# Graph-attention layers written out straight, with the row term taken from an extra projected column and spread over the partitions through DRAM

### Which function is being tuned?

```python
h = relu(layernorm(x))                       # x: 6144 x 128, adj: 6144 x 6144
x = x + softmax(where(adj > 0, h @ W0 @ inp.T, -big) / 0.07) @ inp
for W, a, elu_out in ((W1, a1, False), (W2, a2, True), (W3, a3, False)):
    h = relu(layernorm(x))
    Wh = h @ W
    s = Wh @ a[:128]                         # one value for each query row: the row term
    d = Wh @ a[128:]                         # one value for each key
    e = leaky_relu(s[:, None] + d[None, :], 0.2)
    o = softmax(where(adj > 0, e, -9e15), axis=1) @ Wh
    x = x + (elu(o) if elu_out else o)
```

### What was edited?

The row term as a 130th column, a turn, a store and a broadcast.

Before, R was made on TensorE: the vector `va1` (the layer's weights times the first half of `a`), repeated over 128 columns, was multiplied with each half of the transposed block, 384 columns wide, and ScalarE copied the result to R. Now the same vector is the last column of `WX`, so that the projection gives the row term as a column, one value per partition. ScalarE copies the six columns of a block to `s_col`, TensorE turns them into six rows of 128, ScalarE copies these to `s_row`, and SyncE stores them in DRAM and loads them back on all partitions into R. The loops over the blocks of the factored path are written out as Python loops, so slices have fixed places, and `hold` increments its extra semaphore only where a count is a register. The parts of the diff left out are the new arguments, semaphore names, one more wait in the general path and the DRAM tensor `s_scr` of shape (LAYERS, BLOCKS_G, 1, WG).

```diff
...
@@ -120,8 +120,9 @@
         part_max = h_blk[:, 0:WA]
         max_c = sb("max_c", [P, SUB_A], F32)
         identF = sb("identF", [P, P], F32)
-        WX = sb("WX", [P, LAYERS, E], F32)
-        va1 = sb("va1", [P, LAYERS], F32)
+        WX = sb("WX", [P, LAYERS, E + 1], F32)
+        s_col = sb("s_col", [P, 2, SUB_G], F32)
+        s_row = sb("s_row", [P, P], F32)
         sum_b = sb("sum_b", [P, D], F32)
         stats = sb("stats", [P, SUB_G, 6], F32)
         mv = sb("mv", [P, SLOTS, SUB_G, 2], F32)
...
@@ -203,7 +204,8 @@


             engine.wait_ge(semaphore, count)
-            engine.sem_inc(idle, 1)
+            if not isinstance(count, int):
+                engine.sem_inc(idle, 1)

         def g_slot(b):

@@ -284,15 +286,31 @@
                     mask_scr.rearrange("(q h) s p w -> q s p h w", h=2)[ds(q, 1), s].rearrange(
                         "o p h w -> p (o h) w")).then_inc(mask_in[s % 2], 16)

+            def spread_row(l, q):
+
+                n = l * BLOCKS_G + q
+                sp.wait_ge(s_out, n + 1)
+                sp.dma_start(s_scr[l, q].rearrange("o (c p) -> c (o p)", p=P), s_row[0:SUB_G, :]
+                             ).then_inc(s_stored, 16)
+                sp.wait_ge(s_stored, 16 * (n + 1))
+                if n >= 1:
+                    sp.wait_ge(s_taken, 16 * n)
+                sp.dma_start(R_of[l][:, q * WG:(q + 1) * WG], s_scr[l, q].to_broadcast([P, WG])
+                             ).then_inc(s_taken, 16)
+
             def factored(l):
                 sp.sem_inc(x_mask_in, 16 * BLOCKS_X * SAVES)
-                with sp.Fori(0, BLOCKS_G - 1) as q:
+                for q in range(BLOCKS_G - 1):
                     load_mask(l, q, 2)
                     load_mask(l, q, 3)
+                    if q >= 1 and l + 1 < LAYERS:
+                        spread_row(l + 1, q - 1)
                     load_mask(l, q + 1, 0)
                     load_mask(l, q + 1, 1)
                 load_mask(l, BLOCKS_G - 1, 2)
                 load_mask(l, BLOCKS_G - 1, 3)
+                if l + 1 < LAYERS:
+                    spread_row(l + 1, BLOCKS_G - 2)

             def general(l):
                 for s in mask_in:
@@ -307,11 +325,16 @@
                             dma = sp.dma_start(maskx[:, s * SAVE:(s + 1) * SAVE, :],
                                                src[:, :, c * QUERIES:(c + 1) * QUERIES])
                             dma.then_inc(x_mask_in, 16)
+                if l + 1 < LAYERS:
+                    for q in range(BLOCKS_G - 1):
+                        spread_row(l + 1, q)

             sp.wait_ge(scores_ready, BLOCKS_A * PAIRS)
             for l in range(LAYERS):
                 load_mask(l, 0, 0)
                 load_mask(l, 0, 1)
+                for q in range(0 if l == 0 else BLOCKS_G - 1, BLOCKS_G):
+                    spread_row(l, q)
                 either_path(sp, l, general, factored)
             early = (BLOCKS_G - 1) * SUB_G
             sp.wait_ge(x_done, LAYERS * BLOCKS_G - 1)
@@ -352,17 +375,21 @@
                                           h[:, c * D:(c + 1) * D], identF[:, :])
                     mm.then_inc(tr_ready, 1)

-            def project(l, q, hT, banks=4):
+            def project(l, q, hT):

                 for i in range(2):
                     pe.wait_ge(hT_ready, 2 * ((l + 1) * BLOCKS_G + q) + i + 1)
                     half = hT[:, i * WA:(i + 1) * WA]
                     for c in range(3):
-                        mm = pe.matmul(bank(6 + i, 512)[:, c * E:(c + 1) * E], half[:, c * P:(c + 1) * P],
+                        mm = pe.matmul(bank(6 + i, 512)[:, c * (E + 1):(c + 1) * (E + 1)], half[:, c * P:(c + 1) * P],
                                        WX[:, l, :], start=True, stop=True)
                     mm.then_inc(wh_ready, 1)
-                    pe.matmul(bank(banks + i, WA), va1[:, l:l + 1].to_broadcast([P, P]), half,
-                              start=True, stop=True).then_inc(s_ready, 1)
+
+            def turn_s(l, q, at=4):
+
+                n = l * BLOCKS_G + q
+                pe.wait_ge(s_ready, 2 * n + 2)
+                pe.transpose(ps[0:SUB_G, at * 512:at * 512 + P], s_col[:, q % 2, :], identF[:, :]).then_inc(s_turned, 1)

             def g_rows(q):

@@ -459,8 +486,10 @@
                 for q in range(BLOCKS_G):
                     if q >= 1:
                         pe.wait_ge(wh_taken, 2 * (l * BLOCKS_G + q))
-                        pe.wait_ge(s_taken, 2 * (l * BLOCKS_G + q))
-                    project(l, q, hT[:, q * WG:(q + 1) * WG], 2)
+                    project(l, q, hT[:, q * WG:(q + 1) * WG])
+                    if l * BLOCKS_G + q >= 1:
+                        pe.wait_ge(s_out, l * BLOCKS_G + q)
+                    turn_s(l, q, 2)
                     if q + LEAD < BLOCKS_G:
                         turn_block(l, q + LEAD)

@@ -500,16 +529,19 @@
                                 transposes(l + 2, last, h_blk[:, :])
                             if j == 28:
                                 project(l + 1, last, hT_blk)
+                            if j == 31:
+                                turn_s(l + 1, last)
                         sums(q, s, j)

                 block_g(0, 0, None)
                 block_g(1, 1, 0)
-                with pe.Fori(1, BLOCKS_G // 2) as qq:
+                for qq in range(1, BLOCKS_G // 2):
                     for s in range(2):
                         block_g(qq * 2 + s, s, qq * 2 + s - 1)
                 if l + 1 < LAYERS:
                     transposes(l + 2, BLOCKS_G - 1, h_blk[:, :])
                     project(l + 1, BLOCKS_G - 1, hT_blk)
+                    turn_s(l + 1, BLOCKS_G - 1)

             def general(l):
                 pe.sem_inc(p_free, BLOCKS_G * TILES)
@@ -552,16 +584,22 @@
                     act.activation(hT[:, i * WA:(i + 1) * WA], bank(4 + i, WA), ACT.Relu,
                                    accum_out=hs_part[:, ds(2 * q + i, 1)]).then_inc(hT_ready, 1)

-            def projected(l, q, banks=4):
+            def projected(l, q):

                 for i in range(2):
-                    hold(act, wh_ready, 2 * (l * BLOCKS_G + q) + i + 1)
-                    act.activation(U_of[l][:, ds(6 * q + 3 * i, 3), :],
-                                   bank(6 + i, 3 * E).rearrange("p (c k) -> p c k", k=E), ACT.Copy
+                    act.wait_ge(wh_ready, 2 * (l * BLOCKS_G + q) + i + 1)
+                    wh = bank(6 + i, 3 * (E + 1)).rearrange("p (c k) -> p c k", k=E + 1)
+                    act.activation(s_col[:, q % 2, 3 * i:3 * i + 3], wh[:, :, E], ACT.Copy).then_inc(s_ready, 1)
+                    act.activation(U_of[l][:, 6 * q + 3 * i:6 * q + 3 * i + 3, :], wh[:, :, 0:E], ACT.Copy
                                    ).then_inc(wh_taken, 1)
-                    hold(act, s_ready, 2 * (l * BLOCKS_G + q) + i + 1)
-                    act.activation(R_of[l][:, ds((2 * q + i) * WA, WA)], bank(banks + i, WA), ACT.Copy
-                                   ).then_inc(s_taken, 1)
+
+            def row_out(l, q, at=4):
+
+                n = l * BLOCKS_G + q
+                act.wait_ge(s_turned, n + 1)
+                if n >= 1:
+                    act.wait_ge(s_stored, 16 * n)
+                act.activation(s_row[0:SUB_G, :], ps[0:SUB_G, at * 512:at * 512 + P], ACT.Copy).then_inc(s_out, 1)

             def all_blocks(k, hT, l):
                 for q in range(BLOCKS_G + LEAD):
@@ -570,7 +608,8 @@
                     if 1 <= q <= BLOCKS_G:
                         relu_T(k, q - 1, hT[:, (q - 1) * WG:q * WG])
                     if q >= LEAD:
-                        projected(l, q - LEAD, 2)
+                        projected(l, q - LEAD)
+                        row_out(l, q - LEAD, 2)

             def high_g(q):

@@ -661,12 +700,13 @@
                             roots(l + 2, last, 0)
                             relu_T(l + 2, last, hT_blk)
                             projected(l + 1, last)
+                            row_out(l + 1, last)
                     if more:
                         row_factor(last + 2 if last is not None else 1)

                 row_factor(0)
                 block_g(None, True)
-                with act.Fori(0, BLOCKS_G - 2) as last:
+                for last in range(BLOCKS_G - 2):
                     block_g(last, True)
                 block_g(BLOCKS_G - 2, False)
                 block_g(BLOCKS_G - 1, False)
@@ -706,7 +746,7 @@
             for l in range(LAYERS):
                 pro.inc(dve.tensor_copy(WX[:, l, 0:D], Wraw[:, 1 + l, :]))
                 pro.inc(dve.tensor_tensor_reduce(w_dot, Wraw[:, 1 + l, :], a_rows[:, l, 0:D], 1.0, 0.0, ALU.mult,
-                                                 ALU.add, va1[:, l:l + 1]))
+                                                 ALU.add, WX[:, l, E:E + 1]))
                 pro.wait(dve)
                 pro.inc(dve.tensor_tensor_reduce(w_dot, Wraw[:, 1 + l, :], a_rows[:, l, D:2 * D], 1.0, 0.0, ALU.mult,
```

(20 more changed lines are left out.)

### Where does the old version spend its time?

One profiled execution on the slowest core, in us unless ns is written; L12 is line 12 of the kernel. 1 busy time (PEld: TensorE's weight loads), 2 busy tenths in 40 slices (PEclk: granted clock), 3 DMA queues, 4 the chain that ended last, 5 costly groups with the idle time before them and its releaser, 6 DMA issues.

```text
span 2739.0 us, 53181 instructions
## 1 busy us (share of the span) xinstructions
PE 2617.4 (96%) x21506; PEld 2575.7 (94%) x21506; DVE 2189.9 (80%) x3080; ACT 757.3 (28%) x987; POOL 666.8 (24%) x379
## 2 busy tenths in 40 slices
PE   4799999999999998999999979999999989999998
PEld 2699999999999997999999969999999879999998
DVE  6988888888888876888888858888888778887887
ACT  5565556665556653000000010111010110000000
POOL 0377667777667760000000000000000000000000
PEclk8999999999999999999999989999999989999999
DMA  6866766666666610222222212222222212222222
GB/s 251 300 222 202 219 197 199 218 219 202 220 196 198 211 63 19 70 71 72 69 71 69 72 50 70 70 70 70 70 70 70 70 53 70 70 71 77 80 70 81
DMA packets 69659, 329.72 MB, mean 120 GB/s; under 512 B 6320, under 2 KB 7216, under 8 KB 68784
## 3 DMA queue, kind: packets, MB, share of 16 engines
q1 hardware_dynamic: 69424, 326.26, 36.4%
HBM read 279.84 MB, written 46.40 MB: 119 GB/s over the span
## 4 chain that ended last, share of the span: by engine, by line
PE 91%; DVE 4%; issue 2%; POOL 2%; ACT 1%; DMA 1%; DVEq 0%; SPq 0%; POOLq 0%; ACTq 0%
PE ps L487 57%; PE ps L428 18%; PE ps L401 4%; PE ps L400 4%; PE ps L402 4%; POOL arena L337 2%; PE ps L361 1%; PE ps L364 1%; DVE arena L804 1%; PE ps L351 1%; DMA stage<-adj_dram 0%; DVE stats L733 0%; PE ps L419 0%; ACT arena L593 0%; DVE arena L924 0%
## 5 line engine op out<-in xcount | busy, mean ns | idle before, releaser
L924 DVE SCALAR_TENSOR_TENSOR arena<-arena,T,key_hi 128x768 f32<-128x768 uint8 (+1 forms) x1152 | 1144.0, 1016 | 271.7 <-PE ps L487 266.9
L487 PEld LDWEIGHTS ps<-U,arena 128*128 128x128 f32 x9216 | 1035.5, 192 | 21.3 <-issue 11.8
L487 PE MATMUL ps<-U,arena 128*128 128x129 f32 x9216 | 1037.5, 276 | 18.1 <-DVE arena L924 18.1
L337 POOL TENSOR_TENSOR arena<-arena,max_all 128x768 f32<-128x768 f32 x360 | 644.5, 1842 | 332.7 <-ACT max_all L616 332.7
L428 PE MATMUL ps<-U,arena 128*128 128x129 f32 x4608 | 572.8, 275 | 2.0 <-ACT arena L626 2.0
L428 PEld LDWEIGHTS ps<-U,arena 128*128 128x128 f32 x4608 | 563.9, 191 | 2.5 <-issue 1.7
L487 PEld LDWEIGHTS ps<-stage,arena 128*128 128x128 f32 x4608 | 518.6, 192 | 14.7 <-issue 8.6
L487 PE MATMUL ps<-stage,arena 128*128 128x129 f32 x4608 | 519.8, 276 | 12.2 <-DVE arena L924 12.2
L804 DVE SCALAR_TENSOR_TENSOR arena<-stage,ps 128x768 f32<-128x768 uint8 x384 | 365.9, 953 | 153.2 <-PE ps L402 152.0
L815 DVE TENSOR_TENSOR ps<-ps,arena 128x768 f32<-128x768 f32 x352 | 340.2, 966 | 12.1
L609 ACT ACTIVATE stage<-stage 128x1536 uint8<-128x1536 int32 x192 | 282.5, 1472 | 218.8 <-DVE arena L804 191.7
(11 more groups left out here) (102 smaller groups left out, 794.8 us busy)
## 6 DMA issues: line engine op xcount, KB each, us to landing
stage<-adj_dram SPq DMA_DIRECT2D x192, 768.0 KB, 5.0
key_hi<-mask_scr SPq DMA_DIRECT2D x96, 1152.0 KB, 5.8
mask_scr<-stage SPq DMA_DIRECT2D x64, 576.0 KB, 6.4
G<-g_scr SPq DMA_DIRECT2D x14, 384.0 KB, 3.2
X<-x_dram SPq DMA_DIRECT2D x4, 768.0 KB, 9.1
arena<-keys_dram SPq DMA_DIRECT2D x1, 3072.0 KB, 17.5
g_scr<-key_lo SPq DMA_DIRECT2D x8, 384.0 KB, 2.8
U<-values_dram SPq DMA_DIRECT2D x1, 3072.0 KB, 15.3
```

The costliest lines, as they stand in the source:

```text
L337: pool.tensor_tensor(held(n), held(n), max_of(b).unsqueeze(1).to_broadcast([P, 2, WA]), ALU.subtract).then_inc(sub_done, 1)
L487: mm = pe.matmul(bank(2 * s + c // 3, 512)[:, (c % 3) * E:(c % 3 + 1) * E], pring[:, j % RING, c * P:(c + 1) * P], U_of[l][:, j, :], start ...
L924: dve.scalar_tensor_tensor(out=pring[:, j % RING, :].rearrange(two, h=2), in0=R[:, ds(q * WG, WG)].rearrange(two, h=2), scalar=T[:, j:j + ...
```

### How fast was the old version?

| | |
|---|---|
| time, median of 3 runs | 2741.07 us (2739.78 to 2743.4) |
| the profiled execution, its own time | 2740.76 us |
| its span | 2739.0 us |
| TensorE matmul busy | 2617.4 us (96%) |
| VectorE busy | 2189.9 us (80%) |
| ScalarE busy | 757.3 us (28%) |
| GpSimd busy | 666.8 us (24%) |
| chain that ended last, by engine | PE 91%, DVE 4%, issue 2%, POOL 2%, ACT 1%, DMA 1% |
| chain, sums of the graph layers (L487) | 57% of the span |
| DMA moved | 329.72 MB, mean 120 GB/s |
| mean granted TensorE clock | 0.986 of full speed |

### What was predicted before the run?

The prediction took TensorE to bound the kernel where the change acts. Savings of 16.7 (row term) + 9 (jumps) + 2 (transitions) + 2 (opening) = 30 us gave 2711 us, range 2700 to 2726.

### Did it help?

The edit saved 1.4% of the run time.

| | before | after |
|---|---|---|
| time, median | 2740.64 us (4 runs, 2739.78 to 2743.4) | 2703.47 us (4 runs, 2703.15 to 2703.68) |
| ratio, 95% interval | | 0.9863 [0.9845, 0.988] |
| span of the profiled execution | 2739.0 us | 2701.3 us |
| TensorE matmul busy | 2617.4 us | 2588.9 us |

The account below looks back on a forecast made before the run.

Parts of the forecast that it names:

- Row-term matmuls inside the layers: In 14 blocks of the two projecting layers: 1.30 us of matmuls removed, 0.11 us turn added, 1.19 us each, 16.7 us saved.
- Jumps of TensorE's loop: Two jumps back per layer, six in all, each costing the 1.55 us gap; straight code saves 9 us by estimate.
- The transitions: At each transition a 1.28 us row-term pair goes and a column copy comes: 0.8 us saved, near 2 us for both.
- The copy of the extra column: At each transition, ahead of the second half's copy: adds at most the 0.50 us of its larger neighbour.
- The opening: Projection ahead of the first graph layer, mostly bound by VectorE: its last blocks gain 2 us by estimate.
- copies and DMAs stay off the path: For the whole change: copies and DMAs are off the path; no cost was put on them.
- Inside the layers the DMAs are off the path: Store and broadcast sit between mask loads; a load lands 5.8 us after issue, wanted 15 us after the turn: should hide.
- The strongest way to a slower end: Masks delayed 19 us, VectorE starved 4 us at each of 14 blocks: 56 us lost against 30, 2767 us; slower 0.06.

### Why was the prediction right, and which of its terms were too small?

The forecast was 2711 us in a range of 2700 to 2726, and 2703.47 us were measured: 37 us saved where 30 were forecast.

**The main cause.** TensorE is the bound of the graph layers. The change takes two things off it: the row-term matmuls, 1.30 us in each projected block, for which it gives back one turn of the row term's columns into rows, 0.11 us; and the pauses at its loop's jumps back, 1.55 to 2.07 us each, two in a layer. Issuing those matmuls again beside the new path, their result unused, took 21.9 us; putting TensorE's loop back alone took 16.4 us, some 3 us of them lost to stretches at the lower clock. Of the 37.2 us saved, the straight loops alone bring 15.2 us (2741.49 to 2726.29) and the new row term the other 22.

- **Row-term matmuls inside the layers, 16.7 us forecast: right.** The block period fell from 67.61 to 66.43 us, 1.18 to 1.19 us a block, in each of 14 blocks. TensorE passes from sums to projection to sums with no pause, so what is taken off it comes off the time.
- **Jumps of TensorE's loop, 9 us forecast: the mechanism was right, the size too small.** The forecast took one gap of 1.55 us, the shortest of six. The others are 1.60, 1.74, 2.07, 1.91 and 1.76 us, and the sums then start with a further quarter of a microsecond lost. The blocks that held a jump were 1.7 to 2.2 us longer than the others, some 12 us in all. With straight loops alone, the row term left on TensorE, the stretches of sums shrank by 13.6 us; the part above 12 lies in the first blocks of the layers, where the clock was at its lower level for a different time. The Trainium skill ("Advanced Engine Details and Errata", Control Flow Timing) gives 51 ns for a branch and 108 ns for one with a compare. The measured gap is fourteen times the larger of these or more, so the branch itself is not what costs. The same page (ISA Cache) gives TensorE 128 KB of instruction cache in lines of 256 instructions or 16 KB. By that one round of the loop, 96 tiles of 12 matmuls and 12 weight loads, is by estimate 2304 x 64 bytes = 147 KB, so its start would have to be loaded again at each jump. By the same account the straight code, which is longer still, has to be loaded as well; its sums ran without a pause, so the size of the code alone does not explain the gaps. No run here varied the size of the round, so that stays an explanation and is not shown.
- **That VectorE's loop was not the cause** is shown: with VectorE's loop alone put back, no gap came back and every block from a layer's second on kept its period (66.43 us, 64.32 us in the last layer); the sums grew by 1.3 us in all three layers together, in the first blocks, at their start at the lower clock. The trace names VectorE's tile as what ended TensorE's gaps, 10.7 of the 30.3 us of such waits before. In the gaps this misleads. The timeline of the kernel before around the first gap (start us, us, engine, line, and in brackets the idle time before):

```profile
1337.45 1.02 DVE L924 SCALAR_TENSOR_TENSOR arena<-arena,T,key_hi 128x768 f32<-128x768 uint8 x1 [0.32 <-PE ps L487]
1338.79 1.02 DVE L924 SCALAR_TENSOR_TENSOR arena<-arena,T,key_hi 128x768 f32<-128x768 uint8 x1 [0.32 <-PE ps L487]
1340.13 1.02 DVE L924 SCALAR_TENSOR_TENSOR arena<-arena,T,key_hi 128x768 f32<-128x768 uint8 x1 [0.32 <-PE ps L487]
1341.07 0.22 DVE L939 TENSOR_SCALAR den_r<-ps 128x3 f32 x2
...
1341.54 3.72 PE L487 MATMUL ps<-U,arena 128*128 128x129 f32 x31 [1.56 <-DVE arena L924]
```

  VectorE keeps its beat of 1.34 us. L939 comes ahead of its seventh tile of a block, so five tiles of the new block were made before 1340.13, and TensorE, which had none of them to wait for, started its first at 1341.54.
- **The transitions, 2 us forecast: 5.8 us measured.** Two steps were off. The copy of the extra column was set at up to 0.50 us on the path and costs 0.03, as it takes 0.17 us and ends under the larger copy; the stretch from the last sum to VectorE's first reduction shrank by 1.7 and 1.5 us at the two transitions, where 0.8 was forecast. And the wait after VectorE's branch into the second layer fell from 3.08 to 0.48 us, which the forecast did not have; it fell the same way with the loops alone written straight, so it is no gain of the row term.
- **The opening, 2 us forecast: 1.9 us, but by luck: a gain larger than forecast, and a loss that the forecast did not have.** The last blocks did gain: VectorE's reduction of the key terms came 4.2 us earlier (1056.63 against 1060.82). But the wait after its branch into the first layer grew from 0.54 to 2.91 us and took 2.4 us back, as it did with the loops alone written straight (2.82 us). The old row-term matmuls issued beside the new path made the opening 1.8 us longer. The forecast also said that copies and DMAs stay off the path. Here they do not: ScalarE may overwrite the six rows, the turned row term of one block, only when their store to DRAM is done, and the last blocks stand in line for it. The chain of the changed kernel:

```profile
1048.96 0.28 ACT s_row L602
...
1049.25 3.14 DMA s_scr<-s_row
...
1052.48 0.28 ACT s_row L602
...
1052.78 2.62 DMA s_scr<-s_row
...
1055.48 0.27 ACT s_row L602
```

- **Inside the layers the DMAs are off the path: right.** SyncE's queue in the changed kernel, in the first layer, and below it the first tile of VectorE that needs the mask of the last of these loads:

```profile
1444.35 0.29 SPq L293 DMA_DIRECT2D s_scr<-s_row  x1
1445.55 0.34 SPq L298 DMA_DIRECT2D arena<-s_scr  x1
1445.93 0.43 SPq L284 DMA_DIRECT2D key_hi<-mask_scr  x1
...
1460.24 1.02 DVE L964 SCALAR_TENSOR_TENSOR arena<-arena,T,key_hi 128x768 f32<-128x768 f32 x1 [0.42 <-PE ps L516]
```

The store is done within 1.20 us, and the mask load that stood behind it is issued at 1445.93. VectorE needs the mask at 1460.24. The forecast had the load land 5.8 us after its issue, the median of all mask loads; this one took 7.0 us, and the fourteen that stand behind a broadcast took 7.0 to 8.4 us, where twelve of the fourteen loads in the same place took 5.2 to 5.5 us in the kernel before, and the other two 6.7 and 7.0. So the broadcast does slow the mask load behind it, by some 2 us, and 7.3 us are left here, 5.2 to 7.3 us in the twelve blocks in which the mask is wanted within the same layer. The strongest way to a slower end, masks late by 4 us a block, did not come about. The Trainium skill ("DMA: Bandwidth & Descriptors", Anatomy of one DMA — SWDGE (gpsimd) path) puts the fixed cost of a DMA that GpSimd issues near 2.0 us. The store here, 3 KB, is issued by SyncE, and from its issue to the next issue that waited for it the trace has 1.20 us, or 1.21, in twelve of fourteen blocks, 2.05 and 2.21 in the other two. No run here issued one from GpSimd.

### What carries over to other kernels?

Where the chain of waits is one unbroken run of one engine, price a change by that engine's instruction times alone: the block period came out within 0.01 us of that here, though a copy, a turn, a store and a broadcast were added elsewhere. Read a loop's jump back as a cost of the engine that is the bound: compare the block periods with and without a jump, over all jumps and not over one, and write that engine's loop straight first; the jumps of engines that run ahead hide, though VectorE's loop put back still took 2.7 us here, by the wait after its branch. A round trip through DRAM is free only where the schedule leaves it room: inside the layers it left 5 to 7 us to spare, in the dense opening it stood on the chain. Ask too what stands behind it on the same queue.

### What did the runs show of the hardware that was not expected?

- TensorE's jump back cost 1.55 to 2.22 us each time, in two kernels, while with VectorE's loop put back the block periods stayed as they were with straight code, 66.43 us.
- A mask load issued right behind a broadcast of 384 KB on the same queue took 7.0 to 8.4 us to land, where twelve of fourteen in the same place took 5.2 to 5.5 us in the kernel before.
- The wait after VectorE's branch into a layer takes two kinds of values, though VectorE does the same work there in every kernel: 0.54 us ahead of the first layer and 3.08 ahead of the second in the kernel before, 2.91 and 0.48 in the changed one, 2.82 and 0.48 with the loops alone written straight, 3.14 and 0.48 with TensorE's loop put back, 3.65 and 2.79 with VectorE's loop put back. What decides it was not tried.
- One of the twelve gaps, of 2.07 us in the kernel with TensorE's loop put back, was followed by the lower clock: the mean granted clock of the next 3.5 us was 0.55, and the 1152 matmuls after the gap took 1.6 us longer than in the kernel before. After a gap of 2.07 us in the kernel before, and one of 2.22 us in the same kernel, the clock stayed full. So a pause can cost more than itself, but did so once.
- A releaser named by the chain need not be one. In the changed kernel the chain ahead of the third layer names a broadcast:

```profile
2169.42 1.19 DMA s_scr<-s_row
...
2170.62 3.52 DMA arena<-s_scr
...
2174.20 0.16 DVE arena L942
```

  By the program the row factor of block 0 (L942) waits for block 0's broadcast, and this one is block 7's, seven later. From the end of ScalarE's last copy to the first sum it took 8.5 us, against 8.3 in the kernel before, so it can have cost 0.2 us at most. With the old row-term matmuls issued beside the new path, L942's counterpart started 0.7 us before this broadcast had landed, which shows that it does not wait for it.
